# A mixture-of-experts block: a last mixed tile of one half, and the slot-to-row map computed in six pieces

### What does this kernel compute?

```python
h = einsum('bhid,oi,od->bho', x, weighted_sum, weight)          # 4 x 512 x 256
h = concatenate([h, txt], axis=1)                               # 4 x 1024 x 256
h = h + attn(layernorm(h))                                      # 16 heads of 16, 4 kv heads, causal
f = layernorm(h)                                                # 4096 tokens of 256
shared = gelu(f @ Wfc_s + bfc_s) @ Wproj_s + bproj_s            # hidden 1024
topk_p, topk_i = top_k(softmax(f @ Wr), 2)                      # 8 experts, 2 per token
gate = scatter(topk_p / sum(topk_p))
routed = sum_e(gate[:, e] * (gelu(f @ Wfc[e] + bfc[e]) @ Wproj[e] + bproj[e]))
out = h + shared + routed
```

### Which lines change?

The last mixed tile (t = 43) has only its first half: one half's load, gelu, matmuls and store, with 9 halves in place of 10. Its transposes and the split of its gelu stay whole. `route_rows` is cut up: `route_halves(0)` and `route_halves(1)` (the tables of the mixed tiles) run in two front tiles in a row, the bounds of the row map (`row_bounds`) after mixed tile 39's `ffn_step`, and the three passes over all slots (`move_rows`) after those of tiles 40, 41 and 42. `r_gates` is placed two places earlier. The loads of front rows wait for the finished map. The core of the diff:

```diff
@@ -47,7 +47,7 @@
 RT = FULL + MIXED
-HALVES = 2 * MIXED
+HALVES = 2 * MIXED - 1
 FULL_ROWS = FULL * TS
@@ -305,15 +305,15 @@
 -
 -
 r_tiles.0
--
--
 r_gates.0
+-
+-
 c_scatter.7
-r_rows.0
--
--
--
--
+r_half.0
+-
+-
+-
+r_half.1
 -
 -
 -
@@ -377,7 +377,7 @@
     xs_d = nc.dram_tensor("xs_d", (NE * ROWS, 2 * D), F16).ap()
-    ys_d = nc.dram_tensor("ys_d", (RT * TS, D), F32).ap()
+    ys_d = nc.dram_tensor("ys_d", (RT * TS - P, D), F32).ap()
     wl_d = nc.dram_tensor("wl_d", (NE + 1 - EARLY, 4, P, 2, 1024), F16).ap()
@@ -563,6 +563,10 @@
 
+    def halves_of(t):
+
+        return range(1 if t == LASTS - 1 else 2)
+
     def half_index(t):
@@ -707,7 +711,7 @@
             sp.wait_ge(fT_ps, t - 1)
-            for h in range(2):
+            for h in halves_of(t):
                 n = FULL + 2 * (t - MIXES) + h
@@ -798,7 +802,10 @@
                 sp.wait_ge(f_yo, t + 1)
-                sp.dma_start(rows_of(ys_d, t - FRONT), yo[:, t % 2]).then_inc(yo_out[t % 2], 16)
+                n = len(halves_of(t))
+                first = (t - FRONT) * TS
+                sp.dma_start(ys_d[first:first + n * P, :].rearrange("(h p) c -> p h c", p=P), yo[:, t % 2, 0:n]
+                             ).then_inc(yo_out[t % 2], 16)
         load_h2(LASTS)
@@ -809,6 +816,7 @@
 
+        sp.wait_ge(texp_rdy, 5)
         load_front(0)
@@ -998,12 +1006,12 @@
             n = FULL + 2 * (t - MIXES)
-            e = [act.value_load(texp[0:1, n + h:n + h + 1], min_val=0, max_val=NE - 1) for h in range(2)]
+            e = [act.value_load(texp[0:1, n + h:n + h + 1], min_val=0, max_val=NE - 1) for h in halves_of(t)]
             for v in range(UJ):
                 for j in (2 * v, 2 * v + 1):
-                    for h in range(2):
+                    for h in halves_of(t):
                         o = j % 2 * TS + h * P
@@ -1262,8 +1270,8 @@
                     route_tiles()
-                elif name == "r_rows":
-                    route_rows()
+                elif name == "r_half":
+                    route_halves(k)
                 elif name == "r_gates":
@@ -1343,10 +1351,21 @@
 
-        def route_rows():
+        def route_halves(part):
             hge, hgs = (row_s[:, 128 * n:128 * n + HALVES * NE].rearrange("p (t e) -> p t e", e=NE) for n in range(2))
             hfirst = starts[:, FULL:]
+            if part:
+                route(dve.tensor_tensor(behind_full, base_slot[:], cover_e, ALU.add))
+                route(dve.tensor_tensor(skip_e, behind_full, rest_from, ALU.subtract))
+                steps_of(change_e, skip_e)
+                add_steps(hstart, hge, hgs, change_e, hfirst)
+                route(dve.tensor_scalar(hstart, hstart, skip_e[:, 0:1], None, ALU.add))
+                route(dve.scalar_tensor_tensor(last_e, next_slot[:], -float(P), base_slot[:], ALU.add, ALU.max))
+                steps_of(change_e, last_e)
+                add_steps(hcount, hge, hgs, change_e, last_e[:, 0:1].broadcast_to([P, HALVES]))
+                dve.tensor_tensor(x_start[:, FULL:], hcount, hstart, ALU.min).then_inc(texp_rdy, 1)
+                return
             route(dve.tensor_scalar(smalli[:, 16:16 + NE], smalli[:, 0:NE], 7, 7, ALU.logical_shift_right,
@@ -1357,16 +1376,8 @@
             count_tiles(hge, texp[:, FULL:], hcount, hfirst, rest_to)
-            route(dve.tensor_tensor(behind_full, base_slot[:], cover_e, ALU.add))
-            route(dve.tensor_tensor(skip_e, behind_full, rest_from, ALU.subtract))
-            steps_of(change_e, skip_e)
-            add_steps(hstart, hge, hgs, change_e, hfirst)
-            route(dve.tensor_scalar(hstart, hstart, skip_e[:, 0:1], None, ALU.add))
-            route(dve.scalar_tensor_tensor(last_e, next_slot[:], -float(P), base_slot[:], ALU.add, ALU.max))
-            steps_of(change_e, last_e)
-            add_steps(hcount, hge, hgs, change_e, last_e[:, 0:1].broadcast_to([P, HALVES]))
-            dve.tensor_tensor(x_start[:, FULL:], hcount, hstart, ALU.min).then_inc(texp_rdy, 1)
-
+
+        def row_bounds():
             route(dve.tensor_scalar(no_rest, rest_e, 0.0, None, ALU.is_equal))
@@ -1382,20 +1393,27 @@
 
-            def behind(total, bounds, amounts, n, before):
-
-                ge = row_ge[:, :, 0:n]
-                spread_e = lambda a: a.rearrange("p (a e) -> p a e", a=1).broadcast_to([P, 2 * TT, n])
-                route(dve.tensor_tensor(ge, row_f.rearrange("p (t a) -> p t a", a=1).broadcast_to([P, 2 * TT, n]),
-                                        spread_e(bounds), ALU.is_ge))
-                route(dve.tensor_tensor(ge, ge, spread_e(amounts), ALU.mult))
-                route(dve.tensor_reduce(row_skip, ge, AX.X, ALU.add))
-                route(dve.tensor_tensor(total, before, row_skip, ALU.add))
-
-            behind(row_new, base_slot[:, 1:NE], to_next[:, 0:NE - 1], NE - 1, row_f)
-            behind(row_new, behind_full, to_half, NE, row_new)
-            behind(row_f, last_e, shift_e, NE, row_new)
-            dve.tensor_copy(row.rearrange("p t k -> p (t k)"), row_f).then_inc(texp_rdy, 1)
+        def move_rows(total, bounds, amounts, n, before):
+
+            ge = row_ge[:, :, 0:n]
+            spread_e = lambda a: a.rearrange("p (a e) -> p a e", a=1).broadcast_to([P, 2 * TT, n])
+            route(dve.tensor_tensor(ge, row_f.rearrange("p (t a) -> p t a", a=1).broadcast_to([P, 2 * TT, n]),
+                                    spread_e(bounds), ALU.is_ge))
+            route(dve.tensor_tensor(ge, ge, spread_e(amounts), ALU.mult))
+            route(dve.tensor_reduce(row_skip, ge, AX.X, ALU.add))
+            route(dve.tensor_tensor(total, before, row_skip, ALU.add))
+
+        def row_part(n):
+
+            if n == 0:
+                row_bounds()
+            elif n == 1:
+                move_rows(row_new, base_slot[:, 1:NE], to_next[:, 0:NE - 1], NE - 1, row_f)
+            elif n == 2:
+                move_rows(row_new, behind_full, to_half, NE, row_new)
+            elif n == 3:
+                move_rows(row_f, last_e, shift_e, NE, row_new)
+                dve.tensor_copy(row.rearrange("p t k -> p (t k)"), row_f).then_inc(texp_rdy, 1)
 
@@ -1440,8 +1458,8 @@
                 n = FULL + 2 * (t - MIXES)
-                e = [dve.value_load(texp[0:1, n + h:n + h + 1], min_val=0, max_val=NE - 1) for h in range(2)]
-                for h in range(2):
+                e = [dve.value_load(texp[0:1, n + h:n + h + 1], min_val=0, max_val=NE - 1) for h in halves_of(t)]
+                for h in halves_of(t):
                     ins = dve.scalar_tensor_tensor(yo[:, s, h], y[:, h], 1.0 / WS, bpj[:, bass.ds(e[h] * D, D)],
@@ -1531,6 +1549,7 @@
                      more=t + 2 < TILES)
+            row_part(t - MIXES)
             if t > LASTS:
@@ -1674,7 +1693,7 @@
             if isinstance(t, int) and MIXES <= t < LASTS:
-                pe.wait_ge(Xm_in[s], 32 * ((t - MIXES) // 2) + 32)
+                pe.wait_ge(Xm_in[s], 32 * ((t - MIXES) // 2) + 16 * len(halves_of(t)))
             elif routed:
@@ -1705,7 +1724,7 @@
             n = FULL + 2 * (t - MIXES)
-            return [pe.value_load(texp[0:1, n + h:n + h + 1], min_val=0, max_val=NE - 1) * EW + EW for h in range(2)]
+            return [pe.value_load(texp[0:1, n + h:n + h + 1], min_val=0, max_val=NE - 1) * EW + EW for h in halves_of(t)]
 
@@ -1716,7 +1735,7 @@
                     for w, cols in (((w0, slice(0, TS)),) if not isinstance(w0, list) else
-                                    ((w0[0], slice(0, P)), (w0[1], slice(P, TS)))):
+                                    zip(w0, (slice(0, P), slice(P, TS)))):
                         n = 0
@@ -1744,7 +1763,7 @@
                                         start=j == 0 and k == 0, stop=j == FJ - 1 and k == 2)
-            if h == 1:
+            if h == 1 or len(halves) == 1 and t == LASTS - 1:
                 ins.then_inc(f_y, 1)
@@ -1802,7 +1821,7 @@
                 turn(*half_index(t + 2), t + 2 < LASTS)
-            down(*half_index(t), w)
+            down(*half_index(t), w, halves=halves_of(t))
             w = w_next
```

More of the change, by code:

```diff
@@ L307 @@
 r_tiles.0
+r_gates.0
 -
 -
-r_gates.0
 c_scatter.7
-r_rows.0
+r_half.0
 -
```

### What did one profiled run look like?

How to read it: one execution, slowest core, us unless ns; L and a number is a source line. 1 busy time by engine, 2 the same in 40 slices (tenths; PEclk the granted TensorE clock), 3 DMA queues, 4 the chain that set the end, 5 groups by cost and what they waited for, 6 DMA issues and landing times.

```text
span 1167.9 us, 28617 instructions
## 1 busy us (share of the span) xinstructions
PE 1074.2 (92%) x10122; PEld 756.0 (65%) x10123; DVE 723.7 (62%) x1527; ACT 600.4 (51%) x1050; POOL 223.6 (19%) x281
## 2 busy tenths in 40 slices
PE   5269999999997889999998899999999999999994
PEld 4135444544452333434897798998998998888983
DVE  5446686778785898764768545545545545334575
ACT  0136788677876887888554232332232232334541
POOL 1112121305312351430311000000000000001775
PEclk9579999999998999999999899999999999999997
DMA  8011131432334354455967111111111111112675
GB/s 294 19 37 55 37 99 65 140 128 100 123 114 158 109 170 156 143 173 185 353 216 282 37 45 51 48 45 53 46 45 54 45 45 55 38 38 92 183 216 162
DMA packets 78172, 130.06 MB, mean 111 GB/s; under 512 B 8448, under 2 KB 48128, under 8 KB 77952
## 3 DMA queue, kind: packets, MB, share of 16 engines
q1 hardware_dynamic: 71936, 112.01, 28.8%
q0 software_dynamic: 6144, 16.79, 4.5%
HBM read 77.39 MB, written 51.38 MB: 110 GB/s over the span
## 4 chain that ended last, share of the span: by engine, by line
PE 75%; POOL 8%; DVE 6%; issue 5%; ACT 4%; DMA 2%; DVEq 0%; POOLq 0%; SPq 0%; ACTq 0%
PE ps L1724 21%; PE ps L1744 19%; PE ps L1662 10%; PE ps L1648 6%; POOL wts L895 5%; PE ps L1567 5%; PE ps L1644 3%; ACT wts L967 3%; PE ps L1584 2%; PE ps L1579 2%; PE ps L1693 2%; POOL xs_d L876 2%; DMA xs_d<-wts,posi 1%; PE ps L1671 1%; PE ps L1590 1%
## 5 line engine op out<-in xcount | busy, mean ns | idle before, releaser
L967 ACT ACTIVATE wts<-ps 128x1024 f32<-128x1024 f32 (+3 forms) x384 | 292.2, 816 | 54.7 <-PE ps L1648 53.3
L1724 PE MATMUL ps<-work,wts 128*128 128x256 f16 (+1 forms) x2736 | 299.0, 266 | 9.4 <-DVE work L1411 8.8
L986 ACT ACTIVATE work<-ps,bfc_t 128x256 f32<-128x256 f32 x344 | 143.9, 469 | 303.0 <-PE ps L1724 297.6
L1724 PEld LDWEIGHTS ps<-work,wts 128*128 (+1 forms) x2736 | 255.1, 98 | 45.3 <-issue 11.0
L1744 PE MATMUL ps<-wts,work 128*128 (+1 forms) x2304 | 259.2, 273 | 0.0
L1744 PEld LDWEIGHTS ps<-wts,work 128*128 128x128 f16 x2304 | 223.5, 98 | 25.0
L1662 PE MATMUL ps<-wts 128*32 128x512 f32 (+3 forms) x1536 | 165.3, 503 | 0.0
L895 POOL DMA_INDIRECT wts<-ys_d,work x64 | 64.9, 1014 | 476.9 <-DMA ys_d<-stage 457.7
L1429 DVE TENSOR_TENSOR work<-work 128x512 f16<-128x512 f32 x192 | 130.6, 692 | 12.8 <-ACT work L997 7.8
L1411 DVE COPY work<-ps 128x1024 f16<-128x1024 f16 x52 | 35.9, 690 | 164.6 <-PE ps L1693 164.5
L1648 PE MATMUL ps<-wts 64*128 64x512 f16 (+3 forms) x768 | 122.5, 335 | 7.0 <-ACT wts L967 6.6
(11 more groups left out here) (186 smaller groups left out, 1066.2 us busy)
## 6 DMA issues: line engine op xcount, KB each, us to landing
wl_d<-split SPq DMA_DIRECT2D x32, 512.0 KB, 5.0
wts<-wl_d SPq DMA_DIRECT2D x32, 512.0 KB
ys_d<-stage SPq DMA_DIRECT2D x36, 256.0 KB, 2.0
wts<-x SPq DMA_DIRECT2D x16, 512.0 KB, 4.4
stage<-L_ffn_Wfc SPq DMA_DIRECT2D x16, 512.0 KB, 4.8
stage<-L_ffn_Wproj SPq DMA_DIRECT2D x16, 512.0 KB, 5.0
work<-xs_d SPq DMA_DIRECT2D x31, 256.0 KB, 2.6
fs_d<-wts SPq DMA_DIRECT2D x8, 512.0 KB, 3.0
```

The source lines that it names most:

```text
L967: act.activation(pbuf[:, u % 4, :, 0:w], ps[:, 2 * (u % 2):2 * (u % 2) + 2, 0:w], ACT.Exp, scale=HD ** -0.5).then_inc(e_done, 1)
L986: ins = act.activation(G[:, j, :], ps[:, v, a * TS:(a + 1) * TS], ACT.Gelu_apprx_tanh, bias=bfc_t[:, bass.ds(e * FJ + j, 1)], scale=1.0 / WS)
L1724: ins = pe.matmul(ps[:, v, a * TS + cols.start:a * TS + cols.stop], wts[:, bass.ds(w + (wpart * PART + o), P)], XT[:, s, 2 * xpart + c, co ...
```

### What were the times without the change?

| | before |
|---|---|
| median of 3 runs | 1168.48 us (1166.79 to 1169.22) |
| the profiled execution, its time | 1169.86 us |
| its span in the trace | 1167.9 us |
| TensorE matmul busy | 1074.2 us, 92% |
| VectorE busy | 723.7 us, 62% |
| ScalarE busy | 600.4 us, 51% |
| GpSimd busy | 223.6 us, 19% |
| indirect gathers on GpSimd (line 895) | 64, from 1075.7 to 1158.9 us |

### What happened to the run time?

New time over old: 0.9822, so faster.

| | before | after |
|---|---|---|
| median | 1168.85 us (1166.79 to 1169.71) | 1148.53 us (1147.06 to 1149.85) |
| span of the profiled execution | 1167.9 us | 1147.1 us |
| TensorE matmul busy | 1074.2 us | 1064.9 us |
| TensorE waits from 560 us to the end of the mixed tiles | 8.8 us for VectorE | none for VectorE |

The ratio is 0.9822, with a 95% interval of 0.981 to 0.9835: 20.3 us less by the medians, 20.8 us by the spans.

The account below looks back on a forecast made before the run. TensorE was taken to bound the kernel from the front tiles to the last mixed tile. 1168.5 us less 11.9 (wait and slow group) and 6.8 (short tile) gave 1149.8 us; predicted 1150 us, range 1147 to 1157 us.

Parts of the forecast that it names:

- the terms of the short tile: Last mixed tile: half of its up, 4.2 us, and half of its down, 2.6 us, dropped; the end moves by 6.8 us.
- The 8.8 us wait would go.: Front tiles: TensorE's wait for VectorE's copy of a transposed input, queued behind the row tables, would vanish, 8.8 us.
- The slow 48 matmuls behind it would go.: Next up after the wait: 48 matmuls at the low clock, 8.33 us against 5.25 us, would recover about 3.1 us.
- VectorE had about 6 us of slack there, and every piece would fit.: Front tiles: slack 14.8 - 8.8 = 6 us; front pieces of about 2 and 3 us, mixed ones about 3 us each.
- The short tile's up would save 4.2 us.: Last mixed tile: 48 up matmuls of 128 columns dropped at 0.087 us each, 4.2 us.
- Its down would save 2.6 us, and the end would move by no more.: Last mixed tile: half its down, 5.25 / 2 = 2.6 us; with the up, the kernel's end moves by 6.8 us.
- The gathers would keep their rate.: Kernel's end: the 64 gathers' own rate isn't touched, so the end moves with their start, by 6.8 us.
- Some might come back: a late copy, or the last late weights.: VectorE, behind a piece, might release a later copy late, or late weights become the first routed tile's wait; no size given.
- The way to a slower kernel, each piece stalling by itself,: Each of six pieces stalls TensorE about 1 us plus a 3.1 us slow group: 1174 us; chance of slower 0.03.

### Why was the prediction right, and where its terms were off?

The main cause of the 20.3 us: 11.9 us (wait 8.8, slow matmuls 3.1) came from taking a 15.1 us block of small VectorE operations out of the front tiles, where it delayed a copied input that TensorE was waiting for; and about 8.8 us came from halving the last mixed tile, all of it ahead of the 64 gathers that end the kernel: 4.8 in its up, 2.6 in its down, 1.0 in its end on VectorE and 0.4 in its store. The forecast was 1150 us, between 1147 and 1157; 1148.5 us was measured. The forecast gain was 18.7 us; the terms of the short tile fell 2.0 us short, and two differences that the change doesn't explain, 1.4 us lost in the front and 1.5 us gained in the gathers, cancelled by luck.

- *The 8.8 us wait would go.* It did: with the block put back alone, the wait was 8.8 us again and the kernel took 1161.6 us against 1148.5, 13.1 us more.
- *The slow 48 matmuls behind it would go.* They did: 5.24 us in place of 8.33. In the old kernel the granted clock was 1.00 until 643 us and 0.50 from then on, that is the lower of TensorE's two levels, 1.2 GHz, some 4.6 us after its last matmul; with no pause it stays at 1.00. That a long enough wait leaves TensorE to start again on the halved clock is also what the Trainium skill states (TensorE: Matmul & The Clock Gate, section HAM oscillation — how this bites in real kernels), and this trace agrees with its 0.50.
- *VectorE had about 6 us of slack there, and every piece would fit.* Every piece fitted. The size was a little low: a block of 10.1 us at that place made a wait of 3.8 us, the one of 15.1 us a wait of 8.8 us, so the slack was 6.3 us. The two table pieces that stayed took 2.2 and 2.8 us.
- *The short tile's up would save 4.2 us.* This term was mis-sized: it saved 4.8 us (14.48 to 9.64 us from down to down). The mean of 87 ns over all 480 matmuls of 128 columns hid that the half which remained ran at 3.89 / 48 us = 81 ns each and the whole up that it came from took 8.7 us.
- *Its down would save 2.6 us, and the end would move by no more.* The first half held and the second didn't: the work behind the down was put at nothing. From the down ahead of it to the last store's start the tile saved 3.6 us, 1.0 us more, since VectorE ends one half in place of two and reads one expert's number less, and the store took 1.75 us in place of 2.16. The short down ends at 1052.60 us, 0.35 us before VectorE is through with its split of the next tile's gelu, so VectorE's own order, and no longer the down, now holds the last store back, and by this trace a still shorter down would gain nothing. With both halves put back alone the kernel took 1158.2 us, 9.6 us more, where up and down as forecast make 6.8.
- *The gathers would keep their rate.* Nearly: 83.2 us before and 81.7 after, but 82.3, 82.7, 83.0 and 83.5 us in four other kernels whose gathers are the same. The times between the gathers add up to 19.2 us in all six traces; the gathers themselves add up to 64.9 us before, 63.5 us after and 64.0 to 65.3 us in the others. I take this 1.5 us for chance; no run isolated it. The front of the kernel had as much in the other direction: the sixth front tile's down started 1.4 us later after the change, and the first tile's up already did (553.16 against 551.78 us), before anything that the change moves. In the other four kernels that down started anywhere from 0.2 us earlier to 2.1 us later than before.
- *Some might come back: a late copy, or the last late weights.* Neither did. With the stall gone, the first routed up starts at 639.77 us. It waits for all the late weights, and the DMA share falls from 1.08 to 0.65 in the microsecond from 638 and to 0.07 in the next, so they landed about 1 us ahead. Before, the share was 0.02 from 638 us on, 9 us ahead of that up at 647.24. The mask was real, and the margin behind it is small.
- *The way to a slower kernel, each piece stalling by itself,* didn't come near: TensorE waited for none of them. Even all four pieces of the row map in one block of 10.1 us, behind the first mixed tile, left the time at 1148.5 us, since the next copy was still done 2.5 us before it was needed. So the gain came from the place of the work and not from cutting the row map in four.

### What carries over to other kernels?

A block of small operations on an engine that isn't the bottleneck costs nothing until it exceeds the slack of its place; measure that slack (length of the block less the wait that it makes) and look for a stage where that engine has more room before cutting the block up (here VectorE was busy 11.3 of 16 us in the front tiles and 5.5 of 14 us in the mixed ones, and 10.1 us of work cost 5.6 us in the first and nothing in the second). Price a stall of TensorE with the slow matmuls behind it, here 1.8 us on 3.8 and 2.8 to 3.1 us on 8.8. When a tile ahead of a serial tail is shortened, count what every engine does for it, up to the store that releases the tail, and not its matmuls alone.

### What did the runs show of the hardware?

- The granted clock fell late. After a pause of 3.8 us it fell from 1.00 to 0.52 only at 642.7 us, 0.7 us after TensorE had taken up its work again, and cost 1.8 us; after pauses of 8.8 us it had fallen before the work began and cost 2.8 and 3.1 us. Before that run I had put the loss behind the shorter pause anywhere from nothing to 3.1 us.
- Matmuls of 128 columns took well over half the time of those of 256: 81 to 91 ns each before and after the change (77 ns in the short tile of two other kernels) against 109 ns (5.24 / 48), so a tile made of two halves took 13.7 to 14.5 us from down to down where a full one takes 10.9.
